# Attention probabilities: eight key tiles of 13 transposed by DMA, five by TensorE, in place of seven and six

## The chip, the cores and the metric

One Trainium2 chip, of which the kernel uses one core. The metric is the device time of one execution in microseconds (us). Below, TensorE is PE in the rows, VectorE is DVE, ScalarE is ACT, GpSimd is POOL; SP is SyncE, the engine whose queue issues every DMA of this kernel, and SPq in a row is an instruction of that queue.

## The reference, cut to what matters

A decoder layer on x of (4, 256, 512): a gated feed-forward part with a top-k cut, cross attention over 1601 context rows with 32 query heads on 8 key and value heads of width 128, and a small mixture of experts, each followed by a layer norm. The change touches the cross attention:

```python
q = _rmsnorm(q, q_norm_w)
k = _rmsnorm(jnp.repeat(k, GROUPS, axis=1), k_norm_w)
scores = jnp.einsum('bhqd,bhkd->bhqk', q, k) * scale + attention_mask
probs = jax.nn.softmax(scores.astype(jnp.float32), axis=-1)
out = jnp.einsum('bhqk,bhkd->bhqd', probs, v)
```

The second product needs the probabilities with keys on the partitions, so they have to be transposed.

## The kernel before, in words

The attention works in 64 units. An item is a pair of batch and key head; it has two units (u even, u odd), each of 4 tiles of 128 queries against all 1601 keys, which are 13 key tiles of 128 (the last partly filled). Four units make a trip (`BODY`); the first and the last trip are written out, the 14 between are a loop. Within a unit the work of every engine hangs on 13 positions `pos`, and on each engine the instructions run in the order of those positions. While unit u weighs its values, the scores of unit u+1 are made.

TensorE, per unit: four score tiles (12 matmuls each: high and low halves of the fp16 split), written to four PSUM banks, which VectorE reads with the mask (line 2482) before the next score tile may be written; 13 value products (`weigh_values`); and `transpose_p` (line 2586), which turns one key tile of the four query tiles with four transposes. Position `P_AT[n]` weighs the key tile `P_TILES[n]` that TensorE turned at the position where `TURN_AT` names n. ScalarE copies each turned tile to fp16 (line 2443), VectorE makes its low half (line 2521).

The other `ND` key tiles are turned by DMA. Per query tile j, `halves_hi` (GpSimd, line 2294, for j = 0 and 2; ScalarE, line 2300, for j = 1 and 3) writes the high fp16 half of the first `ND`·128 columns to `halves`, `halves_lo` (VectorE, line 2304, or GpSimd, line 2309) the low half; then `turn_halves` on SP issues two DMA transposes (line 2192), one for each half. `halves` has two slots, so the high half of j = 3 waits until the transposes of j = 1 have landed. Eight DMA transposes go out per unit.

SP runs one list in order: transposes j = 0 at position 2; at position 3 the loads, values of the next item in odd u of one parity and keys, queries and row factors in the other (lines 2157 and 2163, or 2140, 2147 and 2148); at 4 `store_inverse`, four small stores of the inverse softmax sums (line 2199); transposes j = 1 at position 5; at 6 `load_inverse` (line 2204), which first waits until those four stores have landed; transposes j = 2 at 8 and j = 3 at 11; `store_o` (line 2210) at 12. Each wait is an instruction of its own (lines 103 and 104), and everything behind it in the list waits with it.

The next values are scaled by GpSimd at position 1 of an even unit (`scale_v`, line 2269), split by ScalarE at positions 3 and 6 (line 2405) and by GpSimd at position 6. This is so in the first unit too.

Of the kernel before, what the change touches and what calls it, by code (L numbers as in the profile page):

```python
# [1942 lines left out]
def attention(chip, mask, qS, kS, vS, rS, iS, oS, output):  # L1943
# [22 lines left out]
    ND = 7  # L1966
    NP = NT - ND
    DW = ND * P
    P_AT = (0, 1, 2, 5, 8, 11)
    P_TILES = (7, 8, 9, 12, 10, 11)  # L1970
# [3 lines left out]
    TURN_AT = {2: 3, 5: 4, 8: 5, 10: 0, 11: 1, 12: 2}  # L1974
    assert NP * BODY % RING == 0 and NP * BODY % TB == 0 and KP == NT * P and len(P_AT) == NP
# [23 lines left out]
    inv_b = chip.at("inv_b", [P, QW], 50560)  # L1999
# [6 lines left out]
    def t_bank(m):  # L2006

        return psum[:, SB + m % TB, :]
# [58 lines left out]
    def last_unit(i, u):  # L2067
        return last_trip(i) and u == BODY - 1

# [62 lines left out]
    def splits_kq(i, u):  # L2132
        return u % 2 and not last_trip(i)
# [220 lines left out]
    def gpsimd(pool):  # L2354
        def position(i, u, pos):
# [9 lines left out]
            if pos == 1 and splits_v(i, u):  # L2365
                scale_v(pool, v_item(i, u)[0])
# [71 lines left out]
    def scalar(act):  # L2438
        def split_p(i, u, n):
# [3 lines left out]
            act.copy(pT_hi[:, m % RING], t_bank(m)).then_inc(pT_hi_act, 1)  # L2443
# [5 lines left out]
        def position(i, u, pos):  # L2449
# [3 lines left out]
            if pos in (2, 5, 8) and after:  # L2453
                exp(act, i, u + 1, TURN_AT[pos] - 2)
            if pos == NT - 1 and exists(i, u + 2):
                exp(act, i, u + 2, 0)
            if pos in (2, 8) and after:
                halves_hi_act(act, i, u + 1, TURN_AT[pos] - 2)
# [5 lines left out]
            if pos == 3 and splits_v(i, u):  # L2464
                split_v_hi(act, *v_item(i, u), 0)
# [50 lines left out]
    def vector(dve):  # L2516
        def split_p(i, u, n):
            m, step = NP * u + n, turn_step(i, u, n)
            dve.wait_ge(pT_hi_act, done(scalar_step(i, u, n)))
            r = slice(0, 96 if n == TAIL_AT else P)  # L2520
            dve.tensor_tensor(pT_lo[r, m % RING], t_bank(m)[r], pT_hi[r, m % RING], ALU.subtract).then_inc(pT_lo_done, 1)  # L2521
# [55 lines left out]
    def tensor(pe):  # L2577
        def transpose_p(i, u, n):
            m, step, kt = NP * u + n, turn_step(i, u, n), P_TILES[n]
# [4 lines left out]
            pe.wait_ge(pT_lo_done, done(step - TB))  # L2584
            for j in range(QT):
                last = pe.transpose(t_bank(m)[:, P * j:P * (j + 1)], p_sb[u % 2][:, j, P * kt:P * (kt + 1)], ident)  # L2586
# [512 lines left out]
```

## Time and profile before

| | us |
|---|---|
| median of 3 runs (2429.22 to 2430.34) | 2429.32 |
| the profiled execution, as a whole | 2432.23 |
| its span, first to last instruction | 2430.4 |
| attention's stretch in it, about | 960 to 2220 |
| TensorE busy | 2383.0 (98%) |
| VectorE busy | 1829.1 (75%) |
| ScalarE busy | 1593.3 (66%) |
| GpSimd busy | 1463.5 (60%) |
| mean granted TensorE clock | 0.998 |

DMA-issuing instructions and waits do not count as busy in this table, so SP has no row in it: what SP does is read from the chain of waits, from its timeline and from the waits of its queue. The DMA share is the mean busy share of the 16 DMA engines; over short windows it can come out a little over 1.

### The profile page before, as it was taken

The page shows a single profiled execution, that of the slowest core. Times are in us where ns is not written, and L with a number is a line of the kernel's source. Part 1 is how long each engine was busy: PE and PEld are TensorE (multiplying, and loading weights), DVE is VectorE, ACT ScalarE, POOL GpSimd, SP SyncE. Part 2 cuts the span into 40 slices and gives each one's busy share as a digit, 9 for nine tenths or more (in the row PEclk, how much of TensorE's full clock was granted, in tenths as well). Part 3 has the DMA queues.
Part 4 walks back from the last instruction along what each step waited for, and adds up shares of the span by engine and source line. Part 5 has one row for each costly group of instructions (what it writes and reads, how often), then busy time and mean ns, then how long its engine had stood idle before and what let it go on. Part 6 is the DMA issues. An engine that isn't in the chain of part 4 may idle for free.

```text
span 2430.4 us, 45071 instructions
## 1 busy us (share of the span) xinstructions
PE 2383.0 (98%) x12414; PEld 1650.8 (68%) x12414; DVE 1829.1 (75%) x2707; ACT 1593.3 (66%) x3248; POOL 1463.5 (60%) x1365
## 2 busy tenths in 40 slices
PE   9999999999999999999999999999999999999998
PEld 8878888888888886555555555555555555556887
DVE  5899999996865446777777777777777777776544
ACT  3187787787552556677777777777777777776321
POOL 0077877787640236787777777777777777763000
PEclk9999999999999999999999999999999999999999
DMA  6334433443364446888888888888888888879432
GB/s 232 119 101 120 130 106 110 130 112 112 120 211 135 150 133 199 196 177 194 186 197 182 196 183 202 193 184 197 185 198 183 198 183 200 193 145 244 149 109 65
DMA packets 749053, 398.43 MB, mean 164 GB/s; under 512 B 493265, under 2 KB 696145, under 8 KB 748977
## 3 DMA queue, kind: packets, MB, share of 16 engines
q1 hardware_dynamic: 748976, 397.52, 64.6%
q8 instruction: 35, 0.57, 0.1%
q14 instruction: 42, 0.34, 0.0%
HBM read 183.85 MB, written 96.11 MB: 115 GB/s over the span
## 4 chain that ended last, share of the span: by engine, by line
PE 45%; SPq 33%; issue 10%; DMA 8%; DVE 1%; POOL 1%; ACT 1%; POOLq 0%; ACTq 0%; DVEq 0%
SPq L2192 20%; PE banks L206 12%; PE banks L208 11%; PE banks L207 11%; PE banks L1137 8%; DMA inverse_sums<-p_invT 6%; SPq L2199 3%; SPq L2163 2%; SPq L2210 2%; PE banks L436 2%; SPq L2204 1%; SPq L103 1%; SPq L2140 1%; SPq L2157 1%; SPq L104 1%
## 5 line engine op out<-in xcount | busy, mean ns | idle before, releaser
L1058 DVE TENSOR_SCALAR_CACHE_REDUCE flags<-abs_s,thr 128x1376 bf16<-128x1376 f32 x256 | 403.7, 1643 | 1.1
L2521 DVE TENSOR_TENSOR pT_lo<-banks,pT_hi 128x512 f16<-128x512 f32 (+1 forms) x384 | 257.5, 684 | 157.2 <-ACT pT_hi L2443 157.2
L206 PE MATMUL banks<-k_hi,q_hi 128*128 128x416 f16 (+1 forms) x1024 | 342.9, 335 | 8.9 <-DVE t_min L2482 4.5
L207 PE MATMUL banks<-k_lo,q_hi 128*128 128x416 f16 (+1 forms) x1024 | 341.3, 333 | 0.0
L208 PE MATMUL banks<-k_hi,q_lo 128*128 128x416 f16 (+1 forms) x1024 | 341.1, 333 | 0.0
L2443 ACT CAST pT_hi<-banks 128x512 f16<-128x512 f32 x384 | 215.4, 585 | 161.9 <-PE banks L2586 160.9
L2482 DVE CUSTOM_DVE_ANT_0 p_even<-banks,minus_mask,guard_scalars 128x1664 f32<-128x1664 f32 x128 | 249.2, 1947 | 33.3 <-PE banks L208 33.2
L2482 DVE CUSTOM_DVE_ANT_0 p_odd<-banks,minus_mask,guard_scalars 128x1664 f32<-128x1664 f32 x128 | 249.4, 1948 | 30.3 <-PE banks L208 29.4
L2414 ACT ACTIVATE p_even<-p_even,t_min 128x1601 f32<-128x1601 f32 x128 | 209.3, 1635 | 3.0 <-DVE t_min L2486 2.2
L2414 ACT ACTIVATE p_odd<-p_odd,t_min 128x1601 f32<-128x1601 f32 x128 | 209.2, 1634 | 1.0 <-DVE t_min L2486 0.2
L914 ACT ACTIVATE k_sb<-banks,rstd 128x128 f32<-128x128 f32 x392 | 106.8, 384 | 114.6 <-POOL rstd L810 114.6
L206 PE MATMUL banks<-pT_dma,v_hi 128*128 128x512 f16 x448 | 169.8, 379 | 2.0 <-DMA pT_dma<-halves 2.0
L208 PE MATMUL banks<-pT_dma,v_lo 128*128 128x512 f16 x448 | 169.8, 379 | 0.0
L207 PE MATMUL banks<-pT_dma,v_hi 128*128 128x512 f16 x448 | 169.8, 379 | 0.0
L206 PEld LDWEIGHTS banks<-k_hi,q_hi 128*128 128x128 f16 x1024 | 99.9, 98 | 101.9 <-DVE t_min L2482 31.9
L2309 POOL TENSOR_TENSOR halves<-p_odd,halves 128x896 f16<-128x896 f32 x64 | 120.8, 1888 | 75.5 <-ACT halves L2300 75.5
L206 PE MATMUL banks<-kw_hi,c_hi 128*128 128x512 f32 x400 | 160.4, 401 | 0.6 <-DVE p_sb L350 0.4
L207 PE MATMUL banks<-kw_lo,c_hi 128*128 128x512 f32 x400 | 156.4, 391 | 0.0
L208 PE MATMUL banks<-kw_hi,c_lo 128*128 128x512 f32 x400 | 156.4, 391 | 0.0
L208 PEld LDWEIGHTS banks<-k_hi,q_lo 128*128 128x128 f16 x1024 | 100.4, 98 | 73.7 <-issue 0.4
L207 PEld LDWEIGHTS banks<-k_lo,q_hi 128*128 128x128 f16 x1024 | 100.5, 98 | 61.0 <-issue 0.6
L206 PE MATMUL banks<-pT_hi,v_hi 128*128 128x512 f16 x320 | 121.6, 380 | 18.5 <-DVE o_sb L2536 9.6
(286 smaller groups left out, 6512.3 us busy)
## 6 DMA issues: line engine op xcount, KB each, us to landing
raw<-keys SPq DMA_DIRECT2D x32, 800.5 KB, 4.5
keys<-kT_sb SPq DMA_DIRECT2D x50, 512.0 KB, 5.0
values<-v_sb SPq DMA_DIRECT2D x50, 512.0 KB, 3.6
raw<-values SPq DMA_DIRECT2D x32, 768.0 KB
queries<-qT_sb SPq DMA_DIRECT2D x64, 256.0 KB, 2.7
raw<-queries SPq DMA_DIRECT2D x32, 512.0 KB, 5.3
r_sb<-query_roots SPq DMA_DIRECT2D x32, 512.0 KB, 6.5
inv_b<-inverse_sums SPq DMA_DIRECT2D x64, 256.0 KB, 3.5
```

Of the source, the lines that this page charges most:

```text
L206: pe.matmul(out, a_hi, b_hi, start=start, stop=False)
L207: pe.matmul(out, a_hi, b_lo, start=False, stop=False)
L208: return pe.matmul(out, a_lo, b_hi, start=False, stop=stop)
L914: last = act.activation(k_sb[:, at], k_banks(s)[:, at], ACT.Copy, scale=rstd[:, s % RING, g:g + 1])
L1058: bits.done(dve.tensor_scalar(flags[:, tt % 2], abs_s[:, tt], thr[:, tt:tt + 1].bitcast(F32), 0.0, ALU.is_lt, ALU.add, accum_out=out[:, tt ...
L1137: last = pe.matmul(out, a[:, k], b, start=start and k + n == 0, stop=k == 1 and n == 2, skip_group_check=not start)
L2192: sp.dma_start_transpose(pT_dma[u % 2][:, ND * part:ND * (part + 1), P * j:P * (j + 1)], halves[j % 2][:, DW * part:DW * (part + 1)]).then ...
L2309: pool.tensor_tensor(halves[1][:, DW:2 * DW], p_sb[u % 2][:, j, 0:DW], halves[1][:, 0:DW], ALU.subtract).then_inc(lo_pool, 1)
L2414: act.activation(at, at, ACT.Exp, bias=t_min[:, n:n + 1], scale=-1.0, accum_out=p_sum[:, n:n + 1]).then_inc(e_done, 1)
L2443: act.copy(pT_hi[:, m % RING], t_bank(m)).then_inc(pT_hi_act, 1)
L2482: dve.tensor_tensor_reduce(banked(p_sb[u % 2][:, j, 0:KP]), psum[:, 0:SB, 0:SW], banked(minus_mask[:, j % 2]), guards.score_scale, 3.40282 ...
L2521: dve.tensor_tensor(pT_lo[r, m % RING], t_bank(m)[r], pT_hi[r, m % RING], ALU.subtract).then_inc(pT_lo_done, 1)
```

## The change

`ND` goes from 7 to 8: the halves and the DMA transposes are 1024 columns wide in place of 896, still eight DMA transposes per unit. TensorE turns five key tiles per unit, at positions 2, 6, 10, 11 and 12 (before 2, 5, 8, 10, 11, 12), and weighs them at positions 0, 1, 2, 5 and 9. A turn takes the PSUM bank n mod 3, and how many turns back a bank was last read is listed in `TURNS_BACK`. ScalarE's exponentials stay at positions 2, 5 and 8. The buffer `inv_b` moves. In the first unit alone, `scale_v` moves on GpSimd from position 1 to 5, and the first of ScalarE's splits of the values from 3 to 6.

```diff
-    ND = 7
+    ND = 8
-    P_AT = (0, 1, 2, 5, 8, 11)
-    P_TILES = (7, 8, 9, 12, 10, 11)
+    P_AT = (0, 1, 2, 5, 9)
+    P_TILES = (8, 9, 10, 12, 11)
-    TURN_AT = {2: 3, 5: 4, 8: 5, 10: 0, 11: 1, 12: 2}
+    TURN_AT = {2: 3, 6: 4, 10: 0, 11: 1, 12: 2}
+    EXP_AT = {2: 1, 5: 2, 8: 3}
+    TURNS_BACK = (2, 2, 5, 3, 3)
...
-    inv_b = chip.at("inv_b", [P, QW], 50560)
+    inv_b = chip.at("inv_b", [P, QW], 20864)
...
-            if pos == 1 and splits_v(i, u):
+            if pos == 1 and splits_v(i, u) and not first_unit(i, u):
                 scale_v(pool, v_item(i, u)[0])
...
+            if pos == 5 and first_unit(i, u):
+                scale_v(pool, v_item(i, u)[0])
...
-            if pos in (2, 5, 8) and after:
-                exp(act, i, u + 1, TURN_AT[pos] - 2)
+            if pos in EXP_AT and after:
+                exp(act, i, u + 1, EXP_AT[pos])
...
-            if pos == 3 and splits_v(i, u):
+            if pos == (6 if first_unit(i, u) else 3) and splits_v(i, u):
                 split_v_hi(act, *v_item(i, u), 0)
...
-            pe.wait_ge(pT_lo_done, done(step - TB))
+            pe.wait_ge(pT_lo_done, done(step - TURNS_BACK[n]))
```

SP's list, in the second unit of the first trip, from the store of the attended rows to the load of the inverse sums. Before (the names after the arrow are the source; 128x7x128 is what one DMA transpose writes):

```order
L2210 DMA attended<-o_sb 128x2x128 x2
L2192 DMA_TRANSPOSE pT_dma_123<-halves_121 128x7x128 x2
L2157 DMA raw<-values 128x12x128
L2163 DMA raw<-values 65x128
L2163 DMA raw<-values 63x128
L2163 DMA raw<-values 65x128
L2163 DMA raw<-values 1x128 x2
L2199 DMA inverse_sums<-p_invT 4x32 x4
L2192 DMA_TRANSPOSE pT_dma_123<-halves_122 128x7x128 x2
L2204 DMA inv_b<-inverse_sums 128x512
```

After:

```order
L2215 DMA attended<-o_sb 128x2x128 x2
L2197 DMA_TRANSPOSE pT_dma_123<-halves_121 128x8x128 x2
L2162 DMA raw<-values 128x12x128
L2168 DMA raw<-values 65x128
L2168 DMA raw<-values 63x128
L2168 DMA raw<-values 65x128
L2168 DMA raw<-values 1x128 x2
L2204 DMA inverse_sums<-p_invT 4x32 x4
L2197 DMA_TRANSPOSE pT_dma_123<-halves_122 128x8x128 x2
L2209 DMA inv_b<-inverse_sums 128x512
```

Nothing moves on SP; only the size of the DMA transposes differs.

ScalarE in the first unit, from the high half of tile 1 to that of tile 3. Before:

```order
L2300 CAST halves_122<-p_odd 128x896
L2405 CAST v_hi_116<-raw 128x832
L2443 CAST pT_hi<-banks 128x512
L2414 ACTIVATE p_odd,p_sum<-p_odd,t_min 128x1601
L2405 CAST v_hi_116<-raw 128x832
L2407 CAST v_lo_118<-raw 128x128
L2443 CAST pT_hi<-banks 128x512
L2414 ACTIVATE p_odd,p_sum<-p_odd,t_min 128x1601
L2300 CAST halves_122<-p_odd 128x896
```

After:

```order
L2305 CAST halves_122<-p_odd 128x1024
L2421 ACTIVATE p_odd,p_sum<-p_odd,t_min 128x1601
L2450 CAST pT_hi<-banks 128x512
L2412 CAST v_hi_116<-raw 128x832 x2
L2414 CAST v_lo_118<-raw 128x128
L2421 ACTIVATE p_odd,p_sum<-p_odd,t_min 128x1601
L2305 CAST halves_122<-p_odd 128x1024
```

The first split of the values now stands behind the exponential of tile 2 and the copy of the turned tile, and one copy of a turned tile is gone.

GpSimd at the same place, from the low half of the keys on. Before:

```order
L2257 TENSOR_TENSOR k_lo_110<-raw,k_hi_108 128x2x416 x2
L2269 TENSOR_SCALAR raw<-raw,guard_scalars 128x1664
L2269 TENSOR_SCALAR raw<-raw,guard_scalars 128x128
L2309 TENSOR_TENSOR halves_122<-p_odd,halves_122 128x896
L2287 TENSOR_SCALAR p_odd<-p_odd 128x63
L2294 TENSOR_SCALAR halves_121<-p_odd 128x896
```

After:

```order
L2262 TENSOR_TENSOR k_lo_110<-raw,k_hi_108 128x2x416 x2
L2314 TENSOR_TENSOR halves_122<-p_odd,halves_122 128x1024
L2292 TENSOR_SCALAR p_odd<-p_odd 128x63
L2299 TENSOR_SCALAR halves_121<-p_odd 128x1024
L2292 TENSOR_SCALAR p_odd<-p_odd 128x63
L2274 TENSOR_SCALAR raw<-raw,guard_scalars 128x1664
```

The scaling of the values now stands behind the halves of tiles 1 and 2.

## Rows read from the trace of the kernel before

**Rows 1.** The page: busy time, and its chain that ended last, by engine

```profile
PE 2383.0 (98%) x12414; PEld 1650.8 (68%) x12414; DVE 1829.1 (75%) x2707; ACT 1593.3 (66%) x3248; POOL 1463.5 (60%) x1365
PE 45%; SPq 33%; issue 10%; DMA 8%; DVE 1%; POOL 1%; ACT 1%; POOLq 0%; ACTq 0%; DVEq 0%
```

**Rows 2.** Chain of waits, shares by line, of 1100 to 2100 us

```profile
by line: SPq L2192 44.1%; issue 14.9%; DMA inverse_sums<-p_invT 13.8%; SPq L2199 6.2%; SPq L2163 5.1%; SPq L2210 4.7%; SPq L2204 2.1%; SPq L103 1.8%; SPq L2140 1.7%; SPq L2148 1.4%; SPq L2157 1.3%; SPq L104 1.3%; SPq L2147 1.1%; SPq L2053 0
```

**Rows 3.** SP's own timeline, an item's second half: start, us, line, operation

```profile
1523.51 0.39 SPq L2204 DMA_DIRECT2D inv_b<-inverse_sums  x1
1524.26 5.36 SPq L2192 DMA_TRANSPOSE pT_dma<-halves  x4
1529.96 0.97 SPq L2210 DMA_DIRECT2D attended<-o_sb  x2
1531.86 2.57 SPq L2192 DMA_TRANSPOSE pT_dma<-halves  x2
1534.93 0.38 SPq L2140 DMA_DIRECT2D raw<-keys  x1
1535.51 0.36 SPq L2147 DMA_DIRECT2D raw<-queries  x1
1536.86 1.66 SPq L2199 DMA_DIRECT2D inverse_sums<-p_invT  x4
1538.73 3.72 SPq L2192 DMA_TRANSPOSE pT_dma<-halves  x2
1543.62 0.39 SPq L2204 DMA_DIRECT2D inv_b<-inverse_sums  x1
```

**Rows 4.** Waits of the SP queue, of 1100 to 2140 us: us in total, times, longest

```profile
SPq L104 <- DMA inverse_sums<-p_invT: 30.2, 27, 1.4
```

**Rows 5.** Instructions by tile, inv_b, then pT_dma: min/median/max ns, first and last start

```profile
L2204 SPq DMA_DIRECT2D inv_b<-inverse_sums x56: 381/391/438, 1111.7 to 2186.8; - x56
L2204 SPq MOVE inv_b<-inverse_sums x54: 29/29/29, 1111.7 to 2149.2; - x54
L2192 SPq DMA_TRANSPOSE pT_dma<-halves x450: 1220/1233/3053, 1100.0 to 2199.0; - x150
```

**Rows 6.** Waits of 1100 to 2200 us: who for whom, us, times, longest

```profile
ACT halves L2300 <- DMA pT_dma<-halves: 110.2, 54, 2.8
PEld banks L206 <- DVE t_min L2482: 26.2, 99, 0.3
```

**Rows 7.** TensorE's pieces in the chain of waits, 2131 to 2152 us

```profile
2149.73 0.44 PE banks L2586 x4
```

**Rows 8.** Busy by window: PE, PEld, DVE, ACT, POOL, clock, DMA share, GB/s

```profile
1524.30:1529.60 5.30, 5.30 (x34) 3.21 (x32) 4.03 (x8) 4.10 (x6) 3.74 (x4) 1.00 0.95 180
1537.00:1540.00 3.00, 3.00 (x19) 1.61 (x17) 2.67 (x4) 2.76 (x6) 1.86 (x3) 1.00 0.99 397
1500.00:1700.00 200.00, 198.20 (x1129) 113.07 (x1128) 157.43 (x236) 153.36 (x216) 150.77 (x144) 1.00 0.84 193
```

**Rows 9.** Groups by line, 1100 to 2200 us: count, busy us, mean ns, idle before

```profile
L2309 POOL TENSOR_TENSOR halves<-p_even,halves 128x896 f16<-128x896 f32 x56 | 105.8, 1889 | 15.5 <-ACT halves L2300 14.5
L2300 ACT CAST halves<-p_odd 128x896 f16<-128x896 f32 x56 | 52.6, 938 | 57.5 <-DMA pT_dma<-halves 53.6
```

**Rows 10.** ScalarE's, GpSimd's and TensorE's timelines in the first unit, and a window

```profile
983.08 0.89 ACT L2405 CAST v_hi<-raw 128x832 f16<-128x832 f32 x1 [4.54 <-POOL raw L2269]
...
981.04 2.00 POOL L2269 TENSOR_SCALAR raw<-raw,guard_scalars 128x1664 f32<-128x1664 f32 x2 [6.11 <-DMA raw<-values]
...
985.23 0.39 PE L206 MATMUL banks<-pT_hi,v_hi 128*128 128x512 f16 x1 [2.98 <-DVE pT_lo L2521]
...
987.73 0.55 PE L208 MATMUL banks<-k_hi,q_lo 128*128 128x416 f16 x1
...
987.20:990.70 3.50, 3.50 (x11) 1.60 (x12) 1.84 (x3) 2.89 (x4) 3.50 (x4) 0.52 0.78 162
```

**Rows 11.** Waits of the SP queue, of 960 to 1072 us

```profile
SPq L104 <- DMA inverse_sums<-p_invT: 4.2, 3, 1.6
SPq L104 <- POOL halves L2294: 3.4, 3, 1.6
SPq L104 <- DVE halves L2304: 1.8, 3, 0.7
SPq L104 <- POOL halves L2309: 1.6, 3, 0.8
```

**Rows 12.** Waits of TensorE, of 2150 to 2222 us, the last units

```profile
PE banks L206 <- DMA pT_dma<-halves: 2.0, 1, 2.0
```

More of the change, by code:

```diff
@@ L1973, in attention @@
     AT = {0: 1, 3: 2, 6: 3, 9: 0}
-    TURN_AT = {2: 3, 5: 4, 8: 5, 10: 0, 11: 1, 12: 2}
-    assert NP * BODY % RING == 0 and NP * BODY % TB == 0 and KP == NT * P and len(P_AT) == NP
+    TURN_AT = {2: 3, 6: 4, 10: 0, 11: 1, 12: 2}
+    EXP_AT = {2: 1, 5: 2, 8: 3}
+    TURNS_BACK = (2, 2, 5, 3, 3)
+    assert NP * BODY % RING == 0 and KP == NT * P and len(P_AT) == NP == len(TURNS_BACK)
     ends = [0, KP, KP + NT * HD, KP + NT * HD + 2 * QW]
@@ L2004, in attention, with t_bank @@
     low_rows = chip.small("low_rows", [P, 2])
-    def t_bank(m):
-        return psum[:, SB + m % TB, :]
+    def t_bank(n):
+        return psum[:, SB + n % TB, :]
     mask_in, k_in, q_in, v_in = (sem(name) for name in ("consts_in", "k_in", "q_in", "v_in"))
@@ L2068, in last_unit, with first_unit @@
         return last_trip(i) and u == BODY - 1
+    def first_unit(i, u):
+        return first_trip(i) and u == 0
     def exists(i, u):
@@ L2442, in split_p @@
             act.wait_ge(pv_done, done(pv_before(i, u, n)))
-            act.copy(pT_hi[:, m % RING], t_bank(m)).then_inc(pT_hi_act, 1)
+            act.copy(pT_hi[:, m % RING], t_bank(n)).then_inc(pT_hi_act, 1)
             if n == TAIL_AT:
@@ L2457, in position @@
             if pos in (2, 8) and after:
-                halves_hi_act(act, i, u + 1, TURN_AT[pos] - 2)
+                halves_hi_act(act, i, u + 1, EXP_AT[pos])
             if pos == 0 and splits_kq(i, u):
@@ L2520, in split_p @@
             r = slice(0, 96 if n == TAIL_AT else P)
-            dve.tensor_tensor(pT_lo[r, m % RING], t_bank(m)[r], pT_hi[r, m % RING], ALU.subtract).then_inc(pT_lo_done, 1)
+            dve.tensor_tensor(pT_lo[r, m % RING], t_bank(n)[r], pT_hi[r, m % RING], ALU.subtract).then_inc(pT_lo_done, 1)
         def invert(i, u):
@@ L2578, in transpose_p @@
         def transpose_p(i, u, n):
-            m, step, kt = NP * u + n, turn_step(i, u, n), P_TILES[n]
+            step, kt = turn_step(i, u, n), P_TILES[n]
             if n == 0:
@@ L2583, in transpose_p @@
                 pe.wait_ge(tail_done, done(tile(i, u, QT - 1)))
-            pe.wait_ge(pT_lo_done, done(step - TB))
+            pe.wait_ge(pT_lo_done, done(step - TURNS_BACK[n]))
             for j in range(QT):
-                last = pe.transpose(t_bank(m)[:, P * j:P * (j + 1)], p_sb[u % 2][:, j, P * kt:P * (kt + 1)], ident)
+                last = pe.transpose(t_bank(n)[:, P * j:P * (j + 1)], p_sb[u % 2][:, j, P * kt:P * (kt + 1)], ident)
             last.then_inc(pT_done, 1)
```

## The prediction

> **What bounds the kernel now.** The busy table comes first: TensorE at 98%, nothing else over 75% [rows 1]. That reads like a kernel bound by TensorE, but the table leaves out whoever only issues DMAs, and the chain of waits beside it spends 33% in SP's queue. Cut to the steady part of the attention, the chain lies in SP's queue and in one DMA almost throughout: 44.1% of it is the DMA transposes of line 2192, 13.8% the landing of the inverse sums [rows 2]. So I read SP's own timeline next [rows 3]. From the load of the inverse sums at 1523.51 on, one instruction follows the other with only its small waits and register work between. A DMA transpose holds SP for 1.233 us (median of 450, [rows 5]). The pauses of an item, which is two units, are all in one place: behind the four stores at 1536.86 the two transposes of j = 1 take 3.72 us where the pair at 1531.86 took 2.57, 1.15 too many, because the loads of keys and queries have just filled the DMA engines; and then SP waits for the stores to land. That wait is 30.2 us in 27 times, 1.12 each, and it is the only one in SP's queue over 1040 us [rows 4]. Slack of SP per item: 1.15 + 1.12 = 2.3 us.
>
> The units' pace: 54 loads of the inverse sums start between 1111.7 and 2149.2, so one unit takes 1037.5/53 = 19.58 us and an item 39.15 [rows 5]. The last two, where no keys or values are loaded any more, take (2186.8 - 2149.2)/2 = 18.8 each. That is about TensorE's own pace. So TensorE has 0.8 us per unit in hand, and SP sets the pace: no free time but that one latency. TensorE hardly shows it, since it reaches it roundabout. ScalarE waits 110.2 us in 54 times for the transposes of j = 1 to leave the buffer [rows 6], its copies of turned tiles come late, VectorE's reading of the scores after them, and TensorE then for VectorE.
>
> **The change part by part.** *TensorE's sixth turn goes.* Four transposes take 0.44 us [rows 7], 64 units give 28.2 us of TensorE time. Its own pace falls from 18.8 to 18.36. As long as SP sets the pace, this is time of an engine that waits, and I cost it at nothing in the steady part. It counts only in the last three units, -1.3 us. ScalarE loses a copy and VectorE a subtraction per unit, both off the chain as well. Each bank now waits for an earlier turn by `TURNS_BACK`; two of the five turns look only two back. Behind this wait stand TensorE's value products, but the turn before lies three to four positions earlier: nothing.
>
> *The halves become a seventh longer.* GpSimd's low half goes from 1.889 to 2.16 us, ScalarE's high half from 0.938 to 1.07 [rows 9]. SP doesn't wait for a half in the steady part [rows 4], and its own list stretches by more between the same two points (two pairs of transposes), so they stay hidden.
>
> *The DMA transposes become 1024 wide.* This is the term that decides. All 450 of the window have one size [rows 5], so the trace can't show the slope. Its lower bound is nothing: plain DMAs hold SP for 0.36 to 0.39 us whether they move the inverse sums, keys or queries [rows 3], so their cost does not follow size. Its upper bound is proportional: 1.233/7 = 0.176 us each. Between the two lies a fixed part like a plain DMA's, 0.39, and seven equal blocks: (1.233 - 0.39)/7 = 0.12. I take 0.176. One transpose moves 128 x 896 x 2 bytes = 229 KB in 1.233 us, 186 GB/s, and in a stretch with nothing but transposes the DMA engines are 95% busy at 180 GB/s, where loads of keys get 397 out of them [rows 8]. So back to back the engines are full at the very rate at which SP issues, and an eighth tile needs its seventh more on both sides. The Trainium skill, in "DMA: Bandwidth & Descriptors", section "Why a DMA increments its semaphore by 16 and not by 1", gives for earlier generations 262,144 cycles of instruction time for an SBUF to SBUF transpose of 8,192 tiles, with one push command per tile. That too is a cost in proportion, and by it alone the item would grow as it does in my sum.
>
> Of an item's 16 transposes two stand between the inverse stores and their landing, where the slack of 2.3 us takes up 2 x 0.176. The other 14 lengthen SP's list: 14 x 0.176 = 2.46 us per item, 39.15 to 41.6. SP is the bound from about 1072 us on, where its waits for halves end [rows 4, 11], to 2149: 1077/39.15 = 27.5 items, and 27.5 x 2.46 = **+67.7 us**. Before that, SP waits some 11 us over 1.75 items [rows 11], most of the four rows; that takes up most of the growth: +1.5.
>
> *The first unit.* GpSimd waits 6.11 us there for the values to land, scales them, and ScalarE, in line behind that, stands 4.54 us with a turned tile behind it; TensorE waits 2.98 us, and after that its granted clock is 0.52 (the 1.2 GHz level) for 3.5 us, in which 11 matmuls take 0.55 in place of 0.34 [rows 10]. With the scaling behind the halves, ScalarE does the exponential and the tile's copy first. Saved is TensorE's wait and the half of the slow stretch, 3.0 + 1.7 = 4.7, or nothing, if the next position waits for the same landing. I take -4.5, since the values land at 981.04 and are only needed a unit later.
>
> *The end.* The last unit waits 2.0 us for DMA transposes [rows 12]; there two pairs more of 0.35 and the longer halves come through: +1.0.
>
> Sum: 67.7 + 1.5 - 4.5 - 1.3 + 1.0 = +64.4. The profiled execution took 2432.2 and would take 2496.6; the median of the runs is 2.9 lower, so 2429.3 + 64.4 = **2494 us**, 2.7% slower.
>
> **The rivals.** *The issue has a fixed part* (0.12 per transpose): 14 x 0.12 x 27.5 = 46, less 3.3: 2472. For it speaks the plain DMA's flat cost, against it the rate of the engines. Half-way values come down to 2460.
>
> *The issue does not grow at all.* SP's list then stays at 39.15 per item, the steady part doesn't change, and what is left is the first unit and the end: 2429 - 4.8 = 2425 at best, 2428 if the first unit only passes its wait on: no difference that can be told. Against it: the engines' 95%.
>
> *TensorE is the bound* after all, and the change pays: 28.2 us of turns and 4.5 of the first unit, 2397. It needs SP's list to give way, that is transposes no longer than now and also an inverse landing that comes earlier; the point is an item of 2 x 18.36 = 36.7 us, while SP's list without any pause is 39.15 - 2.3 = 36.9 even at today's size. For it speak only the 98% and the 26.2 us that TensorE's loads wait for VectorE [rows 1, 6]. The Trainium skill's "Perfetto Trace Analysis", section "Identifying the Most-Contended Engine", has one optimize the engine of highest occupancy, by which taking work off TensorE would be right; it adds that matmul busy share is no good measure for this engine, and this trace agrees with the warning: weight loads are busy 68% [rows 1].
>
> *More than SP.* The growing DMA share, 0.84 now [rows 8], lets the inverse stores land later by as much as the transposes ahead of them grow, so all 16 count (2.82 per item, +77), and TensorE, which would stand about 2.4 us per unit, falls to its lower clock as it did after 2.98 us: some 0.5 to 1 us more per item. 2429 + 77 + 20 - 3 = 2523. It would decide where TensorE's waits gather in one place of a unit.
>
> **How the numbers follow.** Forecast 0.64, fixed part 0.16, more than SP 0.08, no growth 0.06, TensorE's bound 0.06. The range runs from 2450, under the fixed part's case, to 2512, where 14 transposes grow by 0.20 with the first unit's gain missing; it leaves out the last three cases, 0.2. A measurement of this kernel tells about 0.2% from no change. Slower by more than that 0.88, within it 0.06, faster 0.06.
>
> **What the profile of the changed kernel would show.** Right, if the transposes of SP stand at about 1.41 us; if the loads of the inverse sums are 20.8 us apart; if SP's queue still waits for nothing but the inverse sums; if TensorE's busy share falls towards 94% and ScalarE's wait for the transposes grows; if the 2.98 us wait and the stretch at 0.52 in the first unit are gone. Wrong, if the transposes stay near 1.23 or stand between: then the slope was mis-sized, and the time follows at 14 x 27.5 = 385 us per us of it. Wrong in the mechanism, if they grow and units don't.

## The result, and the profile after

| | before | after |
|---|---|---|
| median of the runs, us | 2429.8 (2429.2 to 2431.2) | 2446.9 (2446.6 to 2447.3) |
| the profiled execution, us | 2432.2 | 2446.7 |
| its span, us | 2430.4 | 2443.5 |

The changed kernel is 0.7% slower: ratio 1.007, interval 1.0052 to 1.0087, or 17 us. The forecast was 2494 with a range from 2450. So the sign came as predicted, and the size was missed by a factor of nearly four: 17 us in place of 64, below the range's low end.

The page of the changed kernel, its busy time and its chain by engine, which answer to [rows 1]:

```profile
PE 2357.6 (96%) x12158; PEld 1609.8 (66%) x12158; DVE 1804.1 (74%) x2643; ACT 1577.0 (65%) x3184; POOL 1517.9 (62%) x1365
PE 39%; SPq 27%; issue 13%; POOL 8%; DMA 7%; DVE 3%; ACT 3%; POOLq 0%; ACTq 0%; DVEq 0%
```

TensorE lost 25 us of work and the kernel became longer. (GpSimd's larger share of the chain lies for the most part before 960 us, ahead of the attention, in lines that the change does not touch.) The chain of waits of the changed kernel from 1100 to 2100 us [rows 2]:

```profile
by line: SPq L2197 38.4%; issue 14.1%; DMA inverse_sums<-p_invT 12.0%; SPq L2204 5.6%; SPq L2168 4.6%; SPq L2215 4.1%; PE banks L206 2.4%; PE banks L208 2.2%; PE banks L207 2.2%; SPq L2209 1.8%; SPq L103 1.5%; SPq L2145 1.4%; SPq L2162 1.2%
```

It lies in SP's queue as before, for the most part in the DMA transposes, now of line 2197. Their own rows, with those of the loads of the inverse sums [rows 5] and the waits of SP's queue [rows 4]. In the first two, min/median/max ns, and first and last start in us:

```profile
L2197 SPq DMA_TRANSPOSE pT_dma<-halves x420: 1232/1262/2982, 1099.8 to 2136.8; - x140
DMA to landing us min/median/max: 3.0/3.3/5.3
L2209 SPq MOVE inv_b<-inverse_sums x54: 29/29/34, 1111.6 to 2159.8; - x54
SPq L104 <- DMA inverse_sums<-p_invT: 16.4, 26, 0.9
```

A DMA transpose with an eighth more tiles to turn holds SP for 1.262 us where it held it for 1.233: 0.029 more, not 0.176. The units are (2159.8 - 1111.6)/53 = 19.78 us apart, 0.20 more than before. SP's timeline of the changed kernel, the stretch that answers to [rows 3]:

```profile
1527.28 0.39 SPq L2209 DMA_DIRECT2D inv_b<-inverse_sums  x1
1528.03 5.45 SPq L2197 DMA_TRANSPOSE pT_dma<-halves  x4
1533.81 0.97 SPq L2215 DMA_DIRECT2D attended<-o_sb  x2
1535.71 2.62 SPq L2197 DMA_TRANSPOSE pT_dma<-halves  x2
...
1540.75 1.66 SPq L2204 DMA_DIRECT2D inverse_sums<-p_invT  x4
1542.61 3.92 SPq L2197 DMA_TRANSPOSE pT_dma<-halves  x2
1547.63 0.38 SPq L2209 DMA_DIRECT2D inv_b<-inverse_sums  x1
```

**Where the 13.1 us between the two spans lie.** The load of the inverse sums at 1111.7 comes at the same time in both kernels. The 53 units behind it take 1048.2 us against 1037.5: +10.7. What is left, 2.4, comes after the last of those loads. (The medians are 17 apart: the profiled run of before was 2.4 us over its median, and the rest lies around the spans.)

**SP's books.** I added up SP's instructions for the 26 items from the load at 1111.7 us on in both traces, and found per item:

| us per item (two units) | before | after |
|---|---|---|
| pace | 39.17 | 39.57 |
| 16 DMA transposes | 20.82 | 21.61 |
| of this, what they take beyond 16 times their median | 1.09 | 1.42 |
| wait for the inverse sums to land | 1.12 | 0.61 |

The transposes grew by 0.79: 16 x 0.029 = 0.46 from the median, and 0.33 from those that take longer than it. Nearly all of the 0.33 sits in one transpose of the 16, the second of j = 1 behind the loads of keys, where the DMA engines are full: its median went from 2.24 to 2.63 us. The wait behind them shrank by 0.51, since the same landing was met later. The balance, +0.28, is most of the +0.40 of the pace; the other 0.12 lies in the issue of the other DMAs (0.08) and in small gaps.

### The profile page after: what moved, and what is told of

It reads as the page before. It is cut to its first block, busy times and chain, and to the rows that moved or that the text cites. A ratio compares the mean times of both kernels' runs of the same rounds, so it can differ in the third digit from the quotient of the medians.

```text
span 2443.5 us, 44200 instructions
## 1 busy us (share of the span) xinstructions
PE 2357.6 (96%) x12158; PEld 1609.8 (66%) x12158; DVE 1804.1 (74%) x2643; ACT 1577.0 (65%) x3184; POOL 1517.9 (62%) x1365
## 4 chain that ended last, share of the span: by engine, by line
PE 39%; SPq 27%; issue 13%; POOL 8%; DMA 7%; DVE 3%; ACT 3%; POOLq 0%; ACTq 0%; DVEq 0%
SPq L2197 17%; PE banks L206 11%; PE banks L208 11%; PE banks L207 11%; DMA inverse_sums<-p_invT 5%; PE banks L1137 4%; SPq L2204 2%; SPq L2168 2%; SPq L2215 2%; POOL v_sb L830 2%; POOL rstd L810 1%; ACT k_sb L914 1%; ACT square L904 1%; PE banks L436 1%; PE banks L2593 1%
## 5 line engine op out<-in xcount | busy, mean ns | idle before, releaser
L2528 DVE TENSOR_TENSOR pT_lo<-banks,pT_hi 128x512 f16<-128x512 f32 (+1 forms) x320 | 213.6, 683 | 121.0 <-ACT pT_hi L2450 120.8
L2450 ACT CAST pT_hi<-banks 128x512 f16<-128x512 f32 x320 | 176.2, 587 | 132.8 <-PE banks L2593 131.8
L206 PE MATMUL banks<-pT_dma,v_hi 128*128 128x512 f16 x512 | 194.6, 380 | 3.7 <-DMA pT_dma<-halves 3.6
L207 PE MATMUL banks<-pT_dma,v_hi 128*128 128x512 f16 x512 | 194.6, 380 | 0.0
L208 PE MATMUL banks<-pT_dma,v_lo 128*128 128x512 f16 x512 | 194.6, 380 | 0.0
L2314 POOL TENSOR_TENSOR halves<-p_odd,halves 128x1024 f16<-128x1024 f32 x64 | 136.7, 2136 | 89.9 <-ACT halves L2305 89.9
L2314 POOL TENSOR_TENSOR halves<-p_even,halves 128x1024 f16<-128x1024 f32 x64 | 137.3, 2145 | 36.7 <-ACT halves L2305 36.7
```

Source lines behind the costliest of these rows:

```text
L206: pe.matmul(out, a_hi, b_hi, start=start, stop=False)
L207: pe.matmul(out, a_hi, b_lo, start=False, stop=False)
L208: return pe.matmul(out, a_lo, b_hi, start=False, stop=stop)
L2314: pool.tensor_tensor(halves[1][:, DW:2 * DW], p_sb[u % 2][:, j, 0:DW], halves[1][:, 0:DW], ALU.subtract).then_inc(lo_pool, 1)
L2450: act.copy(pT_hi[:, m % RING], t_bank(n)).then_inc(pT_hi_act, 1)
L2528: dve.tensor_tensor(pT_lo[r, m % RING], t_bank(n)[r], pT_hi[r, m % RING], ALU.subtract).then_inc(pT_lo_done, 1)
```

## The experiments

There are four questions: is it the width or the schedule; is it SP's list; why does a lighter TensorE bring nothing; and what is the first unit worth. All times are medians, all ratios stand against the kernel before on the same chip.

### The width: seven and four blocks in the changed kernel

```diff
-            sp.dma_start_transpose(pT_dma[u % 2][:, ND * part:ND * (part + 1), P * j:P * (j + 1)],
-                                   halves[j % 2][:, DW * part:DW * (part + 1)])...
+            sp.dma_start_transpose(pT_dma[u % 2][:, ND * part:ND * part + 7, P * j:P * (j + 1)],
+                                   halves[j % 2][:, DW * part:DW * part + 7 * P])...
```

TensorE reads block `kt % 7` in place of `kt` (and `kt % 4` with four blocks), so the products of the missing tiles are made from wrong data; all else, the five turns too, is the changed kernel's.

> The changed kernel, but each DMA transpose moves only seven of the eight blocks of 128 columns; TensorE reads an earlier block in place of the eighth, so the attended rows are not the reference's. All else, the halves of 1024 columns and TensorE's five turns, is as in the changed kernel. Theory A (SP's list is the bound and the width of the transposes lengthened it): the transposes return to 1.233 us, an item to 39.15 us, so 10.6 us of the steady part go and the time is 2436. Rival B (the new places of TensorE's turns and of the copies cost the time): it stays at 2447.

> The same with four blocks of eight in each DMA transpose (TensorE reads blocks 0 to 3 twice, so the attended rows are not the reference's). It gives the slope of a transpose's issue. If the issue is nearly fixed, with 0.03 us a block as 1.233 to 1.262 says, it takes 1.14 us; if it is proportional with a floor where SP has other work, 0.65. Theory A: 16 transposes by 0.12 us less per item and emptier DMA engines behind the key loads, so 2447 less 50 to 80: TensorE's own pace of 18.4 us per unit is then the floor, about 2370 to 2400. Rival B: 2447, since no turn has moved.

Measured: 2427.8 us with seven blocks, ratio 0.9998 (0.9988 to 1.0007); 2413.6 with four, 0.994 (0.9923 to 0.9956). The transposes and the inverse loads of the two kernels, first with seven blocks, then with four:

```profile
L2197 SPq DMA_TRANSPOSE pT_dma<-halves x426: 1220/1233/2530, 1099.0 to 2136.6; - x142
L2209 SPq MOVE inv_b<-inverse_sums x54: 29/29/34, 1111.0 to 2146.2; - x54
```

```profile
L2197 SPq DMA_TRANSPOSE pT_dma<-halves x431: 1188/1200/1274, 1103.1 to 2138.9; - x144
L2209 SPq MOVE inv_b<-inverse_sums x54: 29/29/34, 1108.2 to 2131.2; - x54
```

Both came out beside what I expected: 2436 with seven blocks, since I laid only the steady part's 10.6 us to the width, and 2370 to 2400 with four. Two things follow. With the eighth block gone the kernel is back at the time of before, so the whole loss hangs on the width, and the turn taken off TensorE (seven blocks, five turns against seven blocks, six turns) is worth nothing that can be measured. And what the transposes cost SP is nearly fixed: 1.200 us for four blocks, 1.233 for seven, 1.262 for eight. With four blocks none takes over 1.274: no hold-up by the engines is left, and SP's wait for the inverse sums is 51.4 us in place of 30.2, that is SP has slack.

The shortest transpose of each row gives the slope more cleanly than the median: 1.188, 1.220 and 1.232 us here and 1.317 with the sixteen blocks below, which is 0.011 us per block from four to seven, 0.012 from seven to eight and 0.011 from eight to sixteen. So a straight line of some 1.145 us and 0.011 per block fits all four (an estimate from these minima). The median of the eight-block transposes lies 0.030 over their shortest, where that of the others lies 0.012 and 0.013 over theirs. By their place in the unit, and leaving out the one behind the loads of keys, the first transposes of the pairs have medians of 1.23 to 1.26 us with eight blocks, and the second ones, issued right behind, 1.27 to 1.28; with seven blocks both stand at 1.22 to 1.25. Of the 0.029, then, 0.012 is the block itself and the rest is mostly in the second of each pair.

### Is it SP's list? Work added to it in the kernel before

```diff
             if pos == 8 and after:
+                for k in range(8):
+                    sp.sem_inc(sp_passed, 1)
                 turn_halves(sp, i, u + 1, 2)
```

> The kernel before, with eight semaphore increments more in SP's list per unit, behind which nothing waits but SP's own next instruction; 8 x 0.065 = 0.5 us of SP's time, no DMA and no work of another engine. Theory A: an item grows by 1.0 us, 27.5 items by 28: 2458. Rival C (TensorE at 98% is the bound and SP's list only looks tight): 2430.

Measured: 2452.4 us, ratio 1.0098 (1.0081 to 1.0115), 23 us slower. Eight increments hold SP for 8 x 0.0595 = 0.48 us per unit, and nothing else in the kernel is touched. The inverse loads:

```profile
L2204 SPq MOVE inv_b<-inverse_sums x54: 29/29/34, 1111.7 to 2169.4; - x54
```

A unit takes (2169.4 - 1111.7)/53 = 19.96 us, 0.38 more. Four fifths of what is put into SP's list come out as time (2452 where 2458 was expected), so SP's list is the bound of the kernel before. A change that makes this list longer cannot gain by making TensorE's shorter.

### Fewer, larger transposes

One DMA transpose of 16 blocks, high and low half together, in place of two of eight, in the changed kernel:

```diff
-        return landed(TT // 2 + 2 * n + 1)
+        return landed(TT // 2 + n)
...
-        for part, ready in enumerate(((hi_pool, hi_act), (lo_dve, lo_pool))):
+        for ready in ((hi_pool, hi_act), (lo_dve, lo_pool)):
             wait_apart(sp, ready[j % 2], done_down(n), sp_passed)
-            sp.dma_start_transpose(pT_dma[u % 2][:, ND * part:ND * (part + 1), P * j:P * (j + 1)],
-                                   halves[j % 2][:, DW * part:DW * (part + 1)])...
+        sp.dma_start_transpose(pT_dma[u % 2][:, :, P * j:P * (j + 1)], halves[j % 2][:])...
```

> The changed kernel with one DMA transpose of 16 blocks (high and low half together) in place of two of 8: four per unit in place of eight, same bytes. Theory A with a fixed issue: one takes 1.26 + 8 x 0.03 = 1.5 us in place of 2.6 for the pair, 4.4 us of SP's list per unit go, TensorE is the bound at about 18.5 us per unit: 2447 - 60 x 1.25 = 2372. If the issue is only flat up to about eight blocks and the DMA engines' rate holds above that: about 2.6 us each, and 2440 to 2450. Rival B: 2447 whatever SP issues.

Measured: 2449.6 us, ratio 1.01 (1.0078 to 1.0121): nothing gained over the changed kernel's 2446.9. Its transposes, their landing, its inverse loads and the two largest waits of SP's queue:

```profile
L2197 SPq DMA_TRANSPOSE pT_dma<-halves x211: 1317/1925/4385, 1098.7 to 2137.9; - x106
DMA to landing us min/median/max: 4.2/4.4/6.1
L2208 SPq MOVE inv_b<-inverse_sums x54: 29/29/34, 1114.4 to 2161.2; - x54
SPq L104 <- POOL halves L2313: 30.8, 51, 1.1
SPq L104 <- DMA inverse_sums<-p_invT: 13.8, 26, 0.8
```

Its chain from 1100 to 2100 us:

```profile
by line: PE banks L206 15.0%; PE banks L208 13.6%; PE banks L207 13.6%; issue 10.1%; DMA pT_dma<-halves 8.7%; PE banks L2592 6.0%; DVE p_even L2488 4.8%; DVE p_odd L2488 4.3%; SPq L2197 3.4%; DVE o_sb L2542 2.6%; ACT pT_hi L2449 2.1%; SPq L
```

The fixed part is really one per instruction: a 16-block transpose can be issued in 1.317 us. But the median is 1.925 and the longest 4.385; I take it that SP is held up by engines still at work on the data ahead, since the bytes per item are the same. The transposes' issue has all but left the chain, 3.4% of it where it was 38.4%, and yet units are at (2161.2 - 1114.4)/53 = 19.75, as in the changed kernel. So a second limit stands close behind SP's list. It has two parts that this run does not tell apart: a transpose lands 4.4 us after its issue in place of 3.3, and the high half now waits for the low half before either can go, for which SP waits 30.8 us on GpSimd.

### SP relieved: the stores of the attended rows issued by ScalarE

Two stores per unit, which take 0.97 us of SP's list, go to ScalarE's at position 0 of the next unit (the last unit's stay on SP). On the changed kernel and on the kernel before:

```diff
-            if pos == NT - 1:
+            if pos == NT - 1 and last_unit(i, u):
                 store_o(i, u)
...
     def scalar(act):
+        def store_o(i, u):
+            act.wait_ge(o_done, done(unit(i, u)))
+            ...
+                act.dma_start(oS[...], o_sb[...]).then_inc(o_out[u % 2], 16)
...
+            if pos == 0 and not (first_trip(i) and u == 0):
+                store_o(i, u - 1)
```

> The changed kernel with the two stores of the attended rows issued by ScalarE at position 0 of the next unit in place of SP at position 12 (the last unit's stay with SP). SP's list gets 1.3 us shorter per unit, from 19.78 to 18.5. Theory A (SP's list is the bound): the unit falls to TensorE's own pace, 18.4 to 18.7 us, 56 units by 1.1 to 1.4: 2447 less 60 to 75, some 2380. Rival D (the DMA engines at 0.89 busy are the bound, whoever issues): no change, 2447.

> The same move in the kernel before. Theory A: SP's list falls to 18.3 us per unit, TensorE's pace with six turns is 18.8: 56 x 0.75 = 42 us less, 2388; and the changed kernel with this move is then faster than this one by the missing turn, 10 to 25 us, where without it it was 17 slower. Rival D: at the lower DMA share, 0.84, about 2400 to 2429, and faster than the other one.

Measured: 2435.7 us on the changed kernel, ratio 1.0032 (1.0016 to 1.0049); 2418.3 on the kernel before, 0.9963 (0.9949 to 0.9977). Each gained 11 us, where I expected at least 60 and 42, and they stand 17 apart as before, against my expectation that with SP relieved the five turns would come out ahead. The chains from 1100 to 2100 us, first of the changed kernel so relieved, with one of its waits of TensorE, then of the kernel before:

```profile
by line: PE banks L206 15.0%; PE banks L208 14.3%; PE banks L207 14.3%; DMA inverse_sums<-p_invT 12.0%; DMA pT_dma<-halves 11.7%; SPq L2197 9.2%; PE banks L2603 5.9%; DVE p_odd L2499 5.1%; issue 5.0%; SPq L2204 2.7%; SPq L2209 1.0%; DVE p_i
  PE banks L206: 17.2, 27
```

```profile
by line: PE banks L206 26.9%; PE banks L208 25.3%; PE banks L207 25.3%; PE banks L2596 12.2%; DVE p_even L2492 5.0%; issue 1.5%; PE banks L2622 1.1%; PE banks L2620 1.1%; DMA inverse_sums<-p_invT 0.5%; DMA inv_b<-inverse_sums 0.5%; DVE p_od
```

With seven blocks the chain has left SP and the DMA for TensorE. With eight it has only half left: 12% of it is the landing of the inverse sums and 11.7% that of the transposes, for which TensorE waits 17.2 us in 27 times, once per item. One passage of it, behind VectorE's reading of the last scores and the four inverse stores:

```profile
1575.71 5.01 DMA inverse_sums<-p_invT
...
1581.78 1.24 SPq L2197
...
1583.14 1.27 SPq L2197
...
1584.60 1.25 SPq L2197
...
1585.96 4.94 DMA pT_dma<-halves
```

SP's list first waits 5 us for the inverse sums, then issues three transposes, and TensorE waits for the landing of the last: a chain of latencies that runs through the order of SP's list, though SP has time to spare. No run moved that wait behind the transposes. Windows from 1500 to 1700 us, changed kernel relieved, then kernel before relieved; the last columns are the granted clock, the DMA engines' busy share and GB/s:

```profile
1500.00:1700.00 200.00, 192.69 (x1088) 106.78 (x1087) 155.71 (x226) 151.52 (x206) 159.97 (x144) 1.00 0.92 206
```

```profile
1500.00:1700.00 200.00, 199.19 (x1142) 114.63 (x1140) 160.07 (x238) 156.44 (x219) 150.85 (x148) 1.00 0.85 194
```

### What a turn of TensorE is worth once SP is relieved

The window of the relieved kernel before has TensorE busy for 199.19 of 200 us. If it were the bound, each turn taken off would count in full. Three kernels: the relieved changed kernel with seven and with four blocks (five turns; as above, the missing tiles' products are made from wrong data), and the relieved kernel before with the sixth turn's transposes cut to one query block of four (it leaves out the other three, so their products are made from what stood in the bank):

```diff
-            for j in range(QT):
+            for j in range(1 if n == NP - 1 else QT):
                 last = pe.transpose(t_bank(m)[:, P * j:P * (j + 1)], ...)
```

> The changed kernel with its output stores issued by ScalarE instead of SP, and the DMA transposes 7 blocks wide instead of 8 (TensorE reads column block kt % 7 for key tile kt, so the output is not the reference's). Beside the two kernels with moved stores (2435.7 with 8 blocks and five turns, 2418.3 with 7 blocks and six turns) this one has 7 blocks and five turns. Theory A (the eighth block costs through the DMA path even when SP is relieved, and the removed turn is worth something once TensorE is the bound): below 2418, towards 2400; units at 19.1 to 19.25, engines' wait for the transposed tiles gone. Theory B (a floor other than width and TensorE, such as the chain of one unit through the row sums, stands at 19.3): 2418 within 3 us, TensorE below 98% busy in the middle. Theory C (the width is nothing and the five-turn schedule itself is slower once SP is relieved): 2433 or more.

> As the kernel before it, with 4 blocks in each DMA transpose (TensorE reads block kt % 4, so the output is not the reference's): the DMA engines have slack here, and SP spent 1.200 us on each such transpose. What is left is TensorE's list with five turns. Theory A: the same time as with 7 blocks or up to 5 us less, since TensorE's own list is the bound: near 2400 (0.44 us per item less than the 19.34 us per unit measured with six turns would give 19.12). Theory B (floor elsewhere): 2418. If it is far below the 7-block kernel (over 8 us), the DMA path still held at 7 blocks.

> The kernel before with its output stores issued by ScalarE, and TensorE's sixth turn doing one of its four pairs of transposes (the key tile's other query blocks are left out, so the output is not the reference's). It takes some 0.33 us off TensorE's list per unit and nothing off anything else. Theory A (TensorE is the bound at 2418.3, where it is 99.6% busy in the middle): 0.33 us x 64 is 21 us less, near 2400, at least 10 us less. Theory B (TensorE's busy share only follows another chain): 2418 within 3 us.

| median us (ratio to before) | stores on SP | stores on ScalarE |
|---|---|---|
| 8 blocks, 5 turns | 2446.9 (1.007) | 2435.7 (1.0032) |
| 7 blocks, 6 turns | 2429.8 | 2418.3 (0.9963) |
| 7 blocks, 5 turns | 2427.8 (0.9998) | 2422.7 (0.9968) |
| 7 blocks, 6th turn cut to a quarter | not run | 2422.3 (0.9964) |
| 4 blocks, 5 turns | 2413.6 (0.994) | 2413.2 (0.9929) |

The rows were run on different chips, so the ratios compare better than the medians. The intervals of the three relieved seven-block kernels reach from 0.9949 to 0.9980 and overlap: taking 0.33 or 0.44 us per unit off an engine that was busy for 99.6% of the time brought nothing that can be measured. Its busy time just fell. The relieved kernel with the cut turn, the same window:

```profile
1500.00:1700.00 200.00, 196.45 (x1111) 110.93 (x1110) 159.78 (x238) 155.79 (x217) 152.95 (x147) 1.00 0.86 193
```

The relieved kernel with four blocks shows the floor. Its chain by line, and three pieces of it, one unit after the other:

```profile
by line: PE banks L206 26.7%; PE banks L208 25.3%; PE banks L207 25.2%; PE banks L2603 11.3%; DVE p_odd L2499 5.1%; DVE p_even L2499 5.1%; issue 1.1%; DVEq L104 0.1%; DVE t_min L2499 0.1%
...
1254.69 1.95 DVE p_odd L2499
1273.98 1.95 DVE p_even L2499
1293.30 1.95 DVE p_odd L2499
```

Once per unit, every 19.3 us, the chain leaves TensorE and passes through VectorE's reading of one block of scores, 1.95 us (line 2499). In the relieved kernel before it does so only in every second unit (its chain above has `p_even` at 5.0% and `p_odd` at no more than 0.5%), and each unit has a turn more: 38.68 us per item there, 38.57 here, both from one such reading to the next over the steady part. So with five turns a ring of TensorE's scores and VectorE's reading closes 0.06 us per unit below TensorE's own list of six, which is worth 0.11 x 27.5 = 3 us, less than these runs tell apart. With the cut turn the ring stands still nearer: the chain passes VectorE in every unit there too, and an item takes 38.70 us, no less than with the whole turn. Its chain:

```profile
by line: PE banks L206 24.9%; PE banks L208 23.2%; PE banks L207 23.1%; PE banks L2596 10.8%; DVE p_odd L2492 5.1%; DVE p_even L2492 5.1%; issue 2.4%; PE banks L2620 1.1%; PE banks L2622 1.1%; DMA inverse_sums<-p_invT 1.0%; DMA pT_dma<-halv
```

I had expected up to 20 us from a lighter TensorE.

With seven blocks the relieved changed kernel keeps nearly the same steady pace, 38.59 us per item. Of the 9.2 us between its span and that of the four-block one, 5.4 arise between the loads of the inverse sums at 1071.8 and 1115.8 us (1071.6 and 1110.2 there), 1.2 in the 53 units behind them, and 2.4 in the end. Its chain there, and the windows of TensorE, first with seven blocks, then with four:

```profile
1068.28 5.62 DMA pT_dma<-halves
...
1085.28 1.95 DVE p_even L2499
...
1106.12 1.95 DVE p_odd L2499
```

```profile
1076.70:1083.60 6.90, 6.04 (x18) 2.81 (x19) 4.97 (x8) 3.93 (x6) 5.47 (x9) 0.51 0.83 164
```

```profile
1076.70:1083.60 6.90, 6.42 (x36) 3.23 (x34) 6.19 (x10) 4.99 (x7) 4.50 (x4) 1.00 0.73 129
```

The chain waits for one landing of the transposes, TensorE stands for 2.9 us up to 1077.6, and from 1076.7 on its granted clock is 0.51 for 6.9 us, in which it does 18 matmuls where the four-block kernel does 36. So a good part of these 5.4 us is the lower clock and not the landing itself; it was seen in one execution of each. Of the three forecasts for seven blocks (below 2418, 2418 within 3, 2433 or more) none was met, and the four-block kernel came out between its two, 2400 and 2418.

Four blocks give the same time with and without the relief, so there neither SP nor the DMA path counts. From four to eight blocks the time grows by 22.5 us even with SP relieved. That this share of the width's price goes through the landings is what the chain of the relieved changed kernel says; how much of it is the landings, how much the order of SP's list and how much TensorE's clock was not taken apart.

### The first unit

The edit of the first unit alone in the kernel before (`first7`), the changed kernel without it (`nofirst8`), and the relieved kernel before with it.

```diff
-            if pos == 1 and splits_v(i, u):
+            if pos == 1 and splits_v(i, u) and not first_unit(i, u):
                 scale_v(pool, v_item(i, u)[0])
...
+            if pos == 5 and first_unit(i, u):
+                scale_v(pool, v_item(i, u)[0])
...
-            if pos == 3 and splits_v(i, u):
+            if pos == (6 if first_unit(i, u) else 3) and splits_v(i, u):
```

> The kernel before with the edit of the first unit alone (scaling of the values at position 5, first split at 6). My step said 4.5 us saved. Theory A: the first unit ends up to 3 us earlier, but SP's list is full from the fifth unit on, and what of the gain reaches that point stays: between 0 and 3 us, 2426 to 2429. If the lower clock after TensorE's wait was the price: 3 to 5 us, 2424.

> The changed kernel without the edit of the first unit. By theory A the same 0 to 3 us, now lost: 2447 to 2450. The wait of ScalarE for the scaled values (4.5 us) and the stretch of TensorE at the lower clock should be back.

> The kernel before with its output stores issued by ScalarE and the first unit's values scaled and split at later steps, as the changed kernel does. Theory A: with SP relieved, the gain of the first unit (up to 3 us by the first inverse sums) is not given back to SP's list, 2415 to 2417. Theory B: TensorE at its bound later absorbs nothing either, so the same; if the gain is given back, 2418.

Measured: 2427.8 us alone in the kernel before, ratio 0.9998 (0.9989 to 1.0007); 2448.9 for the changed kernel without it, against 2446.9; 2419.7 with it in the relieved kernel, against 2418.3. None differs by more than its interval, and the first two came out within what was expected, the third without its gain. The changed kernel's first unit, ScalarE's and GpSimd's rows and the longest wait of TensorE between 962 and 1003 us [rows 10]:

```profile
985.25 1.67 ACT L2412 CAST v_hi<-raw 128x832 f16<-128x832 f32 x2 [3.70 <-POOL raw L2274]
982.14 3.08 POOL L2274 TENSOR_SCALAR raw<-raw,guard_scalars 128x1664 f32<-128x1664 f32 x2
PE banks L2593 <- ACT p_odd L2421: 3.2, 1, 3.2
```

GpSimd no longer waits for the landing, but ScalarE still waits for GpSimd, 3.7 us in place of 4.54, and TensorE for ScalarE, 3.2 in one piece in place of 2.98. The load of the inverse sums at 1030.4 came at 1027.7, up to 2.7 us earlier, and by 1111.7 both kernels had it at the same time. That need not mean that the gain was lost. Without the edit the changed kernel has this load at 1114.7, and with the edit alone the kernel before has it at 1108.0: in both pairs the edit is worth 3.0 to 3.7 us at that point, and the wider transposes cost as much. In the relieved pair it is worth 0.5 (1110.6 and 1110.1). Each of these is one execution, and the medians show no such gain.

The stretch at the lower clock does not hang on the edit either. The relieved kernel before without it, and then with it:

```profile
988.00:992.00 4.00, 4.00 (x26) 2.49 (x25) 3.33 (x6) 2.44 (x5) 4.00 (x3) 1.00 0.77 159
```

```profile
992.00:996.00 4.00, 4.00 (x18) 2.32 (x17) 2.48 (x4) 2.07 (x3) 3.92 (x8) 0.65 1.04 198
```

Without it TensorE waited 2.7 us and kept its clock, with it TensorE waited 3.0 us and lost it.

The kernel before with its stores issued by ScalarE, 2418.3 us, is the fastest complete version here; with or without the first unit's edit it beats the kernel before by 0.4%, and the changed one by more.

## Why the prediction was right and wrong

**What bounds the kernel: right.** SP's list sets the pace; four fifths of the work added to it came out as time, taking some off gained 11 us until the next limit, and the kernel with seven blocks and five turns ran like before. Of the signs that were named, SP's queue waits for the inverse sums alone, and ScalarE's wait for the transposes grew, from 110.2 to 147.6 us; TensorE's busy share stayed at 96%, and the transposes stayed near 1.23, which was the sign of a mis-sized slope.

**TensorE's turn at nothing: right**, but with a wrong number in it. I held that TensorE's own pace was 18.8 us, as in the last units, so that 0.8 us per unit were in hand. No kernel here went under 19.28 (38.57 per item) in its steady part, and TensorE's list with six turns takes 19.34, so that only 0.24 were in hand: the last units load no keys and values, and are no measure of the steady floor. The rival that TensorE is the bound needed a floor of 18.36, which no run came near even where SP was no limit.

**The longer halves hidden: right** for the steady part of the changed kernel. SP's queue waits for the inverse sums alone, and GpSimd's half grew to 2.14 us as worked out.

**The eighth block: this step failed.** The prediction took 0.176 us for each DMA transpose, the upper of its bounds, and it measures 0.029, a sixth of it. By the prediction's own rule, 14 x 27.5 = 385 us per us, 0.029 gives +11.2 in place of +67.7, and the units' growth gives +10.7. That it fits so well is in part luck: the longer hold-up by full DMA engines, +0.33 us per item, was not in the sum, and the wait for the inverse sums shrank by 0.51 where the sum let it take up two transposes of 16 only, which would be 0.06. The sum so corrected is 11.2 - 3.3 = +7.9 against 13.1 between the spans. The missing 5 us are in the two steps below: 3.0 that the load at 1111.7 should have come earlier (-4.5 + 1.5) and didn't, and 2.7 at the end. Another 4 is the profiled run of before, which was 2.4 over its median, and what lies around the spans.

Why I took the wrong end: DMA engines 95% busy at 180 GB/s while SP issued one transpose of 229 KB after the other [rows 8] looked like a full pipe whose rate the issue follows. The changed kernel's window over four such transposes, where the last two columns are busy share and GB/s, shows that the pipe had more in it:

```profile
1528.10:1533.40 5.30, 4.85 (x30) 2.82 (x29) 3.16 (x8) 4.13 (x6) 3.29 (x4) 1.00 1.00 200
```

200 GB/s, 11% more with the same engines. Issue and transport are two costs: the issue is nearly flat, as that of the plain DMAs of [rows 3] was, which the prediction used for its lower bound and then put aside. The rival's fixed part of 0.39 was too small as well: at 0.011 per block some 1.15 us would be left for none (an estimate from the shortest transposes of four widths). The figure for earlier generations that the Trainium skill gives in "DMA: Bandwidth & Descriptors", section "Why a DMA increments its semaphore by 16 and not by 1", read as a cost in proportion to the tiles as the prediction read it, is not what SP's queue shows here: 1.200, 1.233 and 1.262 us.

**The rivals.** "The issue doesn't grow at all" was nearest in size for the steady part, and got 0.06. "More than SP" had one thing right, the DMA share rising and landings coming later (3.3 us against 3.0), but the wait for the inverse sums got shorter, 16.4 us against 30.2, and TensorE's granted clock didn't fall in the steady part: 1.00 from 1500 to 1700 us. It did fall at its two ends, at 1076.0 and at 2229.7 us, for 3.4 us each, where that of the kernel before did not.

**The first unit: too high.** -4.5 was taken; by their medians the three pairs of kernels give 1.7 and 2.0 us for the edit and 1.4 against it, by their ratios on one chip each 0.5, 1.2 and 1.0 for it, none above the noise. The prediction's lower end, nothing, was the better value for the time: ScalarE's wait stayed and TensorE's came up at another step. The slow clock (0.52 from 987.2 to 990.7) is gone in the changed kernel, but the relieved pair above shows that this isn't the edit's doing.

**The end: too low.** +1.0 against -1.3 from TensorE; measured is +2.4 behind the last load of the inverse sums. TensorE waits 3.6 us for DMA transposes there in place of 2.0 [rows 12], and 4.4 for VectorE's low halves of turned tiles. The waits of TensorE in the changed kernel from 2150 to 2240 us:

```profile
PE banks L206 <- DVE pT_lo L2528: 4.4, 5, 1.9
PE banks L206 <- DMA pT_dma<-halves: 3.6, 1, 3.6
```

The wait of 3.6 us ends at 2229.6, and behind it TensorE, busy throughout, is granted 0.50, which neither of the forecast's terms had:

```profile
2229.70:2233.10 3.40, 3.40 (x9) 1.22 (x8) 0.00 (x0) 0.00 (x0) 2.85 (x2) 0.50 0.91 305
```

That is up to 1.7 us of the 2.7 (an estimate: half of the stretch). The rest I take to be the longer waits.

**What stays open.** Of the 17 us between eight and seven blocks, some 11 are SP's in the steady part. But with SP relieved by 0.97 us per unit 13 to 17 us remain, and how these divide between the later landing of the transposes, that of the inverse sums, the order of SP's list and TensorE's clock at both ends was not taken apart. Nor did a run tell why the second transpose of a pair takes longer than the first with eight blocks, and hardly with seven.

## What to carry to other kernels

When a queue that only issues DMAs sets the pace, look up whether the instruction's time follows its size before pricing a larger one: one run at half the size tells it, and the flat cost of its neighbours in the same timeline is better evidence than the busy share of the DMA engines. An engine at 99.6% in a window is not yet the bound; cut a known slice of its work and see whether the time follows. And several limits can stand within two per cent of each other (here SP's list 19.58, TensorE's list 19.34, the ring of TensorE and VectorE 19.28 us per unit), so that the gain from any one relief ends at the next.

## What the runs showed of the hardware

- A DMA transpose of 128 partitions, SBUF to SBUF in 16 bits, holds SP's queue for 1.200 us with four blocks of 128, 1.233 with seven and 1.262 with eight (medians). With sixteen it is 1.925 in the median. The shortest ones take 1.188, 1.220, 1.232 and 1.317 us: 0.011 to 0.012 us per block.
- Their landing grows more: 2.4, 3.0, 3.3 and 4.4 us.
- The DMA engines show 0.95 busy at 180 GB/s with transposes of seven blocks back to back and 1.00 at 200 with eight. A busy share of 0.95 was no measure of a rate that is used up.
- TensorE's wait of 2.98 us in the first unit was followed by a granted clock of 0.52, the 1.2 GHz level [rows 10]; the changed kernel's wait of 3.2 us there was not: the granted clock is 1.00, the 2.4 GHz level, with TensorE busy for 2.2 us of these 4. In the other places, a wait of 2.7 us kept the clock (the relieved kernel before, first unit), and waits of 2.6 (the changed kernel, up to 1076.3 us), 2.9 and 3.0 us (two relieved kernels) lost it. The length of the wait alone doesn't sort these cases, and what decides was not tested. The seventh number of the row is the clock:

```profile
987.00:991.00 4.00, 2.20 (x14) 1.59 (x15) 0.58 (x1) 3.70 (x6) 3.48 (x3) 1.00 0.93 172
```

- A semaphore increment takes SP 0.06 us, so eight of them per unit cost this kernel 1%.
